# A decoder layer's cross-attention stage: the row maxima one chunk sooner, the out-projections and transposes between other steps

**Profile.** The page is one execution under the profiler, slowest core; times in us unless marked ns, Lnnn a source line. Parts: engine busy times, 40 slices in busy tenths (PEclk is TensorE's granted clock), DMA queues, the critical chain, the costliest instruction groups (busy, mean ns, idle before and its releaser), DMA issues.

```text
span 840.8 us, 12763 instructions
## 1 busy us (share of the span) xinstructions
PE 748.8 (89%) x3844; PEld 389.3 (46%) x3877; DVE 459.4 (55%) x963; ACT 311.2 (37%) x478; POOL 181.2 (22%) x204
## 2 busy tenths in 40 slices
PE   5977699999899999888897799999999999999992
PEld 2633143433333334254442256656555666666551
DVE  2637698998898883352475433155212333333266
ACT  1522046656556656632354433221112222222131
POOL 5423021222122132221011100003761000000472
PEclk9989599999999999999999899999999999999997
DMA  9473735246245202214011149401221222222243
GB/s 269 159 172 94 177 57 118 53 85 120 53 84 119 50 13 46 48 44 151 3 27 30 24 142 349 135 1 38 100 76 44 88 87 87 87 87 76 81 126 113
DMA packets 79440, 78.03 MB, mean 93 GB/s; under 512 B 33486, under 2 KB 71195, under 8 KB 77851
## 3 DMA queue, kind: packets, MB, share of 16 engines
q1 hardware_dynamic: 69676, 60.75, 27.4%
q10 hardware_dynamic: 6648, 8.34, 3.3%
q0 software_dynamic: 3072, 8.39, 3.1%
HBM read 47.05 MB, written 25.03 MB: 86 GB/s over the span
## 4 chain that ended last, share of the span: by engine, by line
PE 65%; DVE 14%; issue 8%; POOL 4%; DMA 4%; ACT 3%; SPq 1%; DVEq 0%; another core or an unknown queue 0%; ACTq 0%; POOLq 0%
PE PS L1224 10%; PE PS L1297 10%; DVE tops L1429 7%; PE PS L977 6%; PE PS L1233 5%; PE PS L1316 5%; PE PS L964 5%; PE PS L918 5%; PE PS L1091 4%; POOL region_r L678 3%; PE PS L936 3%; PE PS L1121 2%; PE PS L1105 2%; PE PS L1062 2%; PE PS L1131 1%
## 5 line engine op out<-in xcount | busy, mean ns | idle before, releaser
L1429 DVE TENSOR_REDUCE tops<-PS 128x1 f32<-128x512 f32 (+3 forms) x304 | 180.7, 650 | 26.2 <-PE PS L922 14.1
L745 ACT ACTIVATE region_r<-PS 128x1024 f32<-128x1024 f32 (+2 forms) x192 | 145.1, 809 | 102.8 <-PE PS L964 102.5
L918 PE MATMUL PS<-region_r 96*128 96x128 bf16 (+3 forms) x576 | 111.5, 285 | 13.9 <-DVE tops L1429 12.2
L1224 PE MATMUL PS<-feat_b,region_s 128*128 128x512 f32 x256 | 118.0, 607 | 0.5 <-DVE region_m L1819 0.5
L964 PE MATMUL PS<-region_r 128*128 128x512 bf16 (+3 forms) x374 | 87.2, 328 | 9.6 <-DMA region_r<-region_r 4.5
L918 PEld LDWEIGHTS PS<-region_r 96*128 96x128 bf16 x576 | 44.8, 100 | 97.4 <-DVE tops L1429 78.6
L1297 PE MATMUL PS<-region_r,region_m 128*128 x188 | 88.7, 594 | 0.4 <-ACT region_m L858 0.4
L977 PE MATMUL PS<-region_r 128*32 128x512 f32 (+3 forms) x768 | 82.3, 503 | 7.2 <-DVE region_s L1505 6.3
L613 POOL TENSOR_SCALAR_AFFINE_SELECT region_r<-region_r 128x512 f32<-128x512 f32 x64 | 40.8, 637 | 179.3 <-ACT region_r L745 179.3
L1224 PEld LDWEIGHTS PS<-feat_b,region_s 128*128 128x128 f32 x256 | 49.5, 195 | 51.9 <-issue 49.8
L1759 DVE TENSOR_TENSOR region_w<-region_m,PS 128x512 f32<-128x512 f32 x32 | 22.0, 687 | 85.9 <-PE PS L1224 72.7
(11 more groups left out here) (143 smaller groups left out, 871.4 us busy)
## 6 DMA issues: line engine op xcount, KB each, us to landing
region_r<-in_rw_dram SPq DMA_DIRECT2D x12, 1024.0 KB, 12.1
slots_x_d<-ntop SPq DMA_DIRECT2D x8, 768.0 KB, 4.5
region_m<-slots_x_d SPq DMA_DIRECT2D x47, 128.0 KB, 2.0
slots_y_d<-region_m SPq DMA_DIRECT2D x47, 128.0 KB, 1.7
q_parts_d<-region_m SPq DMA_DIRECT2D x8, 384.0 KB, 2.5
k_parts_d<-region_m SPq DMA_DIRECT2D x8, 384.0 KB, 2.6
region_r<-q_parts_d SPq DMA_DIRECT2D x8, 384.0 KB, 5.0
region_r<-k_parts_d SPq DMA_DIRECT2D x8, 384.0 KB, 7.4
```

Source lines behind the costliest of these rows:

```text
L745: act.activation(probs[:, st % A.slots, 2 * hp:2 * hp + 2, q0:CH], PS[:, 2 + 2 * hp:4 + 2 * hp, q0:CH], ACT.Exp, scale=SCALE).then_inc(s.e ...
L918: mm = pe.matmul(bank[:, a * w:(a + 1) * w], q_st[0:STACK, p, h0 + a, i * P:(i + 1) * P], k_st[0:STACK, p, h0 + a, k0:k0 + w], start=(a == ...
L1224: mm = pe.matmul(PS[:, 2 * (h % 2) + w, :], ws[:, k, h * P:(h + 1) * P], feat_b[:, k, n * CH:(n + 1) * CH], start=(k == 0), stop=(k == KD ...
L1429: v.tensor_reduce(tops[:, h0:h0 + nh, i, kc], PS[:, banks[k % len(banks)], 0:nh * w].rearrange("p (a w) -> p a w", a=nh), AX.X, ALU.max).t ...
```

**Starting point.**

| | before |
|---|---|
| median of 3 runs | 843.52 us (841.39 to 847.26) |
| profiled execution | 842.62 us |
| its span | 840.8 us |
| TensorE busy (matmul) | 748.8 us, 89% |
| VectorE busy | 459.4 us, 55% |
| ScalarE busy | 311.2 us, 37% |
| GpSimd busy | 181.2 us, 22% |
| chain that ended last, TensorE's share | 65% |
| chain that ended last, VectorE's share | 14% |

**Task.**

```python
x = _layernorm(x + self_attention(x))
qm, km, vm = heads(x @ Wq.T + bq), heads(ctx @ Wk.T + bk), heads(ctx @ Wv.T + bv)
scores = einsum('bnlh,bnph->bnlp', qm, km) / sqrt(16)
scores = where(mask, scores, -1e8)
out = einsum('bnlp,bnph->bnlh', softmax(scores), vm)
x = _layernorm(x + out @ Wo.T + bo)
logits = x @ router_w
```

**Patch.** No operation is added or removed. The max units of chunks 0 to 2 (24) now lie between the projections of chunks 2 and 3, three behind each projection; before, those of chunks 0 and 1 (16) lay there, two behind each. Those of chunk 3 (8) lie in the first four steps; before, those of chunks 2 and 3 lay in the first eight. Transposes of chunks 2 and 3 are issued inside the projections of chunks 1 and 2. The out-projections of the self-attention's last two chunks lie ahead of the projections of chunks 0 and 1; before, both lay behind those of chunk 0. The cross out-projections of chunks 0 and 1, the transposes of chunk 0 and its routing lie between the last eight steps; before, they stood ahead of step 8, behind step 11 and behind step 15. ScalarE's, VectorE's and the DMA queue's orders follow.

```diff
 store_cross_tops(1)
+store_cross_tops(2)
 give_cross_output(0)
-store_cross_tops(2)
+store_cross_tops(3)
 give_cross_output(1)
-store_cross_tops(3)
 give_cross_output(2)
...
         act.activation(feat_b[:, k, n * CH:(n + 1) * CH], PS[:, bank + k, :], ACT.Copy).then_inc(g.turned_taken, 1)
-def take_queries(n):
-    for g in range(NG):
+def take_queries(n, gs=range(NG)):
+    for g in gs:
         act.wait_ge(cs.projected, NG * n + g + 1)
...
                        ACT.Exp, scale=SCALE).then_inc(cs.exp_done, 1)
-def take_logits(n):
+def take_logits(n, bank=4):
     act.wait_ge(logits_ready, n + 1)
-    act.activation(scores[:, TPC * n:TPC * (n + 1), :], PS[:, 4, 0:TPC * NE].rearrange("p (t e) -> p t e", e=NE),
+    act.activation(scores[:, TPC * n:TPC * (n + 1), :], PS[:, bank, 0:TPC * NE].rearrange("p (t e) -> p t e", e=NE),
                    ACT.Copy).then_inc(logits_taken, 1)
...
 take_turned(n1, 0)
-take_queries(0)
 act.wait_ge(ss.values_done, SELF.slots + SELF.ns * NN)
 act.dma_start(kv_copy, kv).then_inc(kv_in, 16)
+take_queries(0, (0, 1))
 norm(n1, 2)
+take_queries(0, (2, 3))
 take_turned(n1, 1)
+take_queries(1, (0, 1))
+take_turned(n1, 2)
 norm(n1, 3)
-take_queries(1)
+take_queries(1, (2, 3))
 for c in range(CPB):
...
 act.dma_start(sw3_s, sw3.rearrange("(k p) n -> p k n", p=P)).then_inc(shared_w_in, 16)
-take_turned(n1, 2)
-take_queries(2)
+take_queries(2, (0, 1))
+take_turned(n1, 3)
+take_queries(2, (2, 3))
 take_cross_tops(0)
-take_turned(n1, 3)
 take_queries(3)
...
     cross_exponentials(0, g)
-cross_exponentials(1, 0)
-cross_exponentials(1, 1)
-take_cross_tops(2)
-cross_exponentials(1, 2)
-cross_exponentials(1, 3)
-take_cross_tops(3)
+    if g == 1:
+        take_cross_tops(2)
+for g in range(NG):
+    cross_exponentials(1, g)
+    if g == 0:
+        take_cross_tops(3)
 for g in range(NG):
     cross_exponentials(2, g)
-norm(n2, 0)
+    if g == 2:
+        norm(n2, 0)
 for g in range(NG):
     cross_exponentials(3, g)
+    if g == 1:
+        take_turned(n2, 0)
+    elif g == 2:
+        take_logits(0, 7)
 norm(n2, 1)
-take_turned(n2, 0, 4)
-take_logits(0)
 shared_silu(0, 0)
...
         pe.wait_ge(cs.queries_taken, NG * n + g - 1)
+    if n == NCH - 1 and g == 1:
+        pe.wait_ge(cs.tops_taken, 1)
     for k in range(KD):
...
     mm.then_inc(cs.values_done, 1)
-def route(n):
+def route(n, bank=4):
     pe.wait_ge(n2.turned_taken, KD * (n + 1))
...
         for k in range(KD):
-            mm = pe.matmul(PS[:, 4, t * NE:(t + 1) * NE], feat_b[:, k, (TPC * n + t) * P:(TPC * n + t + 1) * P], router_s[:, k, :],
+            mm = pe.matmul(PS[:, bank, t * NE:(t + 1) * NE], feat_b[:, k, (TPC * n + t) * P:(TPC * n + t + 1) * P], router_s[:, k, :],
                            start=(k == 0), stop=(k == KD - 1))
...
 turn(n1, 0)
+pe.wait_ge(ss.exp_done, 2 * SELF.ns * NN)
+out_projection(n1, 2, wo_s, ss.o_stored[0], S_OUT * (NN + 1), 2)
 pe.wait_ge(n1.turned_taken, KD)
...
     project_queries(0, g)
-out_projection(n1, 2, wo_s, ss.o_stored[0], S_OUT * (NN + 1))
-out_projection(n1, 3, wo_s, ss.o_stored[1], S_OUT * (NN + 1))
-pe.wait_ge(n1.added, NT)
 turn(n1, 1)
+out_projection(n1, 3, wo_s, ss.o_stored[1], S_OUT * (NN + 1), 2)
 pe.wait_ge(n1.turned_taken, 2 * KD)
...
     project_queries(1, g)
-pe.wait_ge(ss.exp_done, 2 * SELF.ns * NN)
+    if g == 1:
+        turn(n1, 2)
+early = [(n, g, v) for n in range(NCH - 1) for g in range(NG) for v in range(2)]
+pe.wait_ge(n1.added, NT)
 pe.wait_ge(k2_step, 1 + GH)
-for n in range(CPB):
-    turn(n1, CPB + n)
-    pe.wait_ge(n1.turned_taken, KD * (CPB + n + 1))
-    if n:
-        pe.wait_ge(cs.tops_taken, n)
+for n in range(CPB, NCH):
+    pe.wait_ge(n1.turned_taken, KD * (n + 1))
     for g in range(NG):
-        project_queries(CPB + n, g)
-        for v in range(2):
-            cross_unit(n, g, v, 2 + 2 * v, 2)
-    pe.wait_ge(cs.queries_taken, NG * (CPB + n + 1))
-    turn_cross_tops(n)
+        project_queries(n, g)
+        if n == CPB and g == 1:
+            turn(n1, NCH - 1)
+        at = 3 * (NG * (n - CPB) + g)
+        for un, ug, v in early[at:at + 3]:
+            cross_unit(un, ug, v, 2 + 2 * v, 2)
+    pe.wait_ge(cs.queries_taken, NG * (n + 1))
+    turn_cross_tops(n - CPB)
 pe.wait_ge(kv_in, 16)
-for n in range(CPB):
+pe.wait_ge(cs.unit_taken, 2 * NG * (NCH - 1))
+for n in range(NCH):
     pe.wait_ge(cs.top_rows_in[n], 16 * GH)
...
         cross_scores(n, g)
-        cross_unit(CPB + n, g, 0, 0, 1)
+        if n == 0:
+            cross_unit(NCH - 1, g, 0, 0, 1)
         if n or g:
             cross_values(*divmod(NG * n + g - 1, NG))
-        cross_unit(CPB + n, g, 1, 0, 1)
-        if n and g == 1:
+        if n == 0:
+            cross_unit(NCH - 1, g, 1, 0, 1)
+        if (n, g) == (0, 1):
             pe.wait_ge(cs.tops_taken, 2)
             turn_cross_tops(2)
-cross_values(1, NG - 1)
-pe.wait_ge(cs.unit_taken, 2 * NG * NCH)
-out_projection(n2, 0, wxo_s, oxT_in[0], X_OUT)
-pe.wait_ge(cs.tops_taken, 3)
-turn_cross_tops(3)
-for n in range(CPB, NCH):
-    pe.wait_ge(cs.top_rows_in[n], 16 * GH)
-    for g in range(NG):
-        cross_scores(n, g)
-        if g:
-            cross_values(n, g - 1)
-    cross_values(n, NG - 1)
-    if n == CPB:
-        out_projection(n2, 1, wxo_s, oxT_in[1], X_OUT)
+        elif (n, g) == (1, 0):
+            pe.wait_ge(cs.tops_taken, 3)
+            turn_cross_tops(3)
+        elif (n, g) == (2, 0):
+            out_projection(n2, 0, wxo_s, oxT_in[0], X_OUT)
+        elif (n, g) == (3, 0):
+            out_projection(n2, 1, wxo_s, oxT_in[1], X_OUT)
+        elif (n, g) == (3, 1):
+            pe.wait_ge(n2.added, 2 * TPC)
+            turn(n2, 0)
+        elif (n, g) == (3, 2):
+            pe.wait_ge(cs.tops_taken, NCH)
+            route(0, 7)
+cross_values(NCH - 1, NG - 1)
 pe.wait_ge(cs.exp_done, 2 * NG * NCH)
-turn(n2, 0, 4)
-route(0)
 def count_tokens():
...
 pe.wait_ge(cs.o_taken, NG * NCH)
-pe.wait_ge(cs.tops_taken, NCH)
+pe.wait_ge(logits_taken, 1)
 shared_step(0, 0)
 shared_step(0, 1)
-pe.wait_ge(logits_taken, 1)
 out_projection(n2, 2, wxo_s, oxT_in[2], X_OUT, 4)
...
         give_cross_output(e - 1)
-def cross_output_first(n, g):
-    if g:
-        cross_output_turn(NG * n + g)
-    else:
-        take_cross_output(NG * n)
-    if g == NG - 1:
-        give_cross_output(NG * n + g)
 def add_cross(n, bank=0):
...
 v.wait_ge(zeroed, 16 * NN)
-add_block(n1, 2)
-add_block(n1, 3)
+add_block(n1, 2, 2)
 normalise(n1, 2)
+add_block(n1, 3, 2)
 normalise(n1, 3)
-for n in range(CPB):
+for n in range(NCH - 1):
     for g in range(NG):
         take_cross_units(n, g, 2, 2)
-for n in range(CPB):
-    for g in range(NG):
-        take_cross_units(CPB + n, g, 0, 0)
-        if n or g:
-            cross_output_turn(NG * n + g - 1)
-cross_output_turn(2 * NG - 1)
-give_cross_output(2 * NG - 1)
-add_cross(0)
-for g in range(NG):
-    cross_output_first(2, g)
-normalise(n2, 0)
-add_cross(1)
-for g in range(NG):
-    cross_output_first(3, g)
+for e in range(NG * NCH + 1):
+    if e < NG:
+        take_cross_units(NCH - 1, e, 0, 0)
+    if e:
+        cross_output_turn(e - 1)
+    if e == 2 * NG:
+        add_cross(0)
+    elif e == 2 * NG + 2:
+        normalise(n2, 0)
+    elif e == 3 * NG:
+        add_cross(1)
+give_cross_output(NG * NCH - 1)
 steps = 0
```

**Forecast.** The prediction took TensorE, the long pole but not full, to bound the cross-attention stage, so only its idle time could be won. Front 3, middle -2, tail 12, shared expert's start 2: 15 us, 843.5 to 828 us, range 819 to 836.

**Effect.** The kernel now needs 1.6% less time.

| | before | after |
|---|---|---|
| median | 844.92 us (4 runs, 841.39 to 847.26) | 831.37 us (4 runs, 830.37 to 831.85) |
| profiled execution / its span | 842.62 / 840.8 us | 831.32 / 829.6 us |
| TensorE busy (matmul) | 748.8 us | 747.8 us |
| ratio after to before | | 0.9842, 95% interval 0.9813 to 0.9870 |

The kernel takes 13.5 us less. TensorE's work is the same, so what went is time in which it stood still, waited inside a group of matmuls, or ran at half its clock. Four landmarks of TensorE's timeline cut the stage: the transposes of chunk 0, the first max unit, the first cross out-projection, and the shared expert's first matmul.

What follows compares the result with a forecast made beforehand.

Steps and rivals of the forecast that it cites:

- The matmuls stay: Cross-attention stage: matmuls keep number and shape, only TensorE's idle time is won, and an earlier stage end reaches the kernel's end.
- Front, 3 us of its 4.8 idle: Start of the stage, 33.0 us: moved out-projections and transposes fill TensorE's waits for copies, winning 3 of 4.8 us idle.
- Middle, a loss of 2 us: Max units moved from steps to between projections: 7.6 us saved, against 5.3, 3.2 and 1 spent; a loss of 2.
- 7.6 saved in four steps without units: Middle: steps carrying two max units took 4.2 us each, without them 2.3; four steps lose theirs, saving 7.6.
- 9.5 spent where the units went: Middle: eight units between projections cost 5.3 us, third-unit waits 3.2, and the hand-over to the first scores 1.
- The wait of the third unit: Middle, between projections: the third of every three max units waits about 0.4 us for a reduce, eight times, 3.2 us.
- Tail, 12 us: Last eight steps, 45.0 us: gains from filled idle time, 4 us from stretched score groups and 2 from clock, 12 in all.
- 6 of idle: Tail: out-projections fill score-exponential waits; of 10.3 us idle, 4 stay for two VectorE waits and one ScalarE table exchange.
- 4 of stretched score groups: Tail: score groups stretched by waits from 1.3 to 2.0 us should give 4 us more.
- 2 of clock: Tail: the granted clock, 0.92 before, should give 2 us if TensorE is denser.
- 2 more at the shared expert's start: Behind the tail: starting the shared weights' matmuls at full clock gives perhaps 2 us.
- It ends not faster: Last eight steps: VectorE's adds and ScalarE's table exchanges hold up each by 2.4 us, 19 us lost, 847 us.

**Why the prediction was right.**

The stage has three stretches here: the front, from the transposes of chunk 0 to the first max unit; the middle, to the first cross out-projection; and the tail, to the shared expert's first matmul.

The main cause of the 13.5 us is that the out-projections, transposes and routing of the cross stage's first chunks were put between its last eight steps, where TensorE had stood idle for exponentials and adds: 9.8 us of idle time there before, 4.4 after. With that alone put back, the kernel took 845.4 us, 1.0004 of the kernel before: all of the gain was lost. The second cause is the front: with the self-attention's out-projections and the transposes put back to their old places alone, it took 0.9932 of before, where the changed kernel takes 0.9842 and, measured again, 0.9855. The third part, the max units one chunk sooner, gives nothing: with it alone put back the kernel took 0.9823. The parts do not add up: beside the changed kernel's second ratio (0.9855, 12.2 us) the tail is worth 12.6 us, the front 6.5 and the units -2.7, together 16.4. Each ratio is uncertain by 0.003 to 0.005, some 2.5 to 4 us, and the parts act on each other: with the old tail behind the new front and the sooner units, a wait of 2.80 us stood ahead of the first out-projection, where the kernel before had 1.60.

Point by point:

- *The matmuls stay, only TensorE's idle time can be won, and an earlier end of the stage reaches the end.* Right. TensorE was busy for 748.8 us before and 747.8 after; the routed part starts 13.2 us earlier, and the medians differ by 13.5.
- *Front, 3 us of its 4.8 idle.* Right in mechanism, too small: 5.7 us. Idle fell from 4.8 to 0.2, and the rest lies in TensorE's busy time. The adds and the copies for which the prediction kept 1.8 us back were covered wholly, since the next chunk's work stood behind them.
- *Middle, a loss of 2 us: 7.6 saved in four steps without units, 9.5 spent where the units went.* The total came, 2.5, and by luck: both halves were smaller. The projections with their units took 7.4 us more, and the steps only 4.9 less, since they now hold the scores of step 8 (1.90 us), which the sum left out; without these they saved 6.8, and the loss is some 0.6. The wait of the third unit was said to be 0.4 eight times. The profile shows 0.47 us idle, but it was worth more: with a third pair of banks a projection with its units took 3.68 us in the place of 4.42, 0.74 less, and the middle 4.4 us less: 60.9 us, beside 62.0 with the units put back. So what the units' part lost, it lost by having two pairs of banks for three units.
- *Tail, 12 us: 6 of idle, 4 of stretched score groups, 2 of clock; and 2 more at the shared expert's start.* The idle fell from 9.8 to 4.4, about as said, though what stayed is another set: no wait for VectorE's adds, 1.95 us for the exchange of tables, and 2.2 at the end of the last step. The eight score groups took 14.4 us before, and 12.6 and 11.7 in the changed kernel's two profiles: 2 to 3 of the 4. The step that failed is the clock: that a denser TensorE would give back 2 us in the tail and 2 behind it. The start of the shared expert did come: its first 16 matmuls took 8.81 us before and 7.1 after, in each of the six profiles with the new tail. But falls came elsewhere. The kernel before has one in the tail and two in the shared expert; the changed kernel's first profile one and one, its second none and three, so two or three are left of three. The granted clock over the tail was 0.92 before, and 0.90 and 1.00 after. The tail then took 35.3 or 32.8 us, and the shared expert's stretch behind it 145.9 or 149.3. Together they take 181.2 and 182.1 us, beside 191.3 before: 9 to 10 us won in the place of 14, some of it the scores of step 8 that left the tail. In these two profiles, what the clock gives in one of the two stretches it takes back in the other.
- *It ends not faster if VectorE's adds and ScalarE's exchange of tables hold up each of the last eight steps by 2.4 us.* It did not come: one step of the eight waited 1.95 us for the exchange. Without the exchange (the kernel left out a square root) it took 0.9823 of before, within the interval of the changed kernel, and its tail and shared expert together 181.5 us: what the exchange costs the end is too small to be told from noise here.

So the sum of 15 us came near 13.5 with two errors that offset: 2.7 too little in the front, 4 to 5 too much in the tail and behind it, most of it clock. That the total fits is in part luck. What is not settled is what decides where the clock falls. In the six profiles with the new tail, two have a fall inside the tail, one in the shared expert and a shared expert of 145.9 us; four have none in the tail, three in the shared expert and one of 149.3 to 151.0 us; six profiles are too few to say whether the one keeps the others away.

**What to carry to other kernels.**

Where two engines hand work to and fro in short steps, look for independent work of the same engine that stands in a block before or behind, and put it into the steps; price it by the idle time of those steps and a part of what their stretched groups could give, and price what the clock may give back at nothing. When more items are put between two others, count the buffers: three units on two pairs of banks cost 0.74 us a round, and a third pair, which lay free but for one chunk's transposes, took 5.2 us off the whole. Put back each part of a many-part change alone: here one part carried it, one added to it, and one lengthened its stretch by 3.4 us.

**What the runs showed of the hardware.**

The granted clock falls to half after the same instructions in one execution and not in another. Ahead of the second chunk's shared matmuls in the changed kernel TensorE waits 0.74 us, then does 16 narrow matmuls of the routing, and then eight matmuls that take 3.68 us; in the second profile of the same kernel the same wait and the same routing are followed by 5.38 us for the same eight (granted clock 0.64 from 496 to 500 us, 1.00 in the first profile from 499 to 503):

```profile
497.71 1.96 PE L1148 MATMUL PS<-router_s,feat_b 128*128 128x16 f32 x16 [0.74 <-ACT feat_b L762]
499.52 3.68 PE L1235 MATMUL PS<-feat_b,region_s 128*128 128x512 f32 x8
```

```profile
494.91 1.96 PE L1148 MATMUL PS<-router_s,feat_b 128*128 128x16 f32 x16 [0.74 <-ACT feat_b L762]
496.71 5.38 PE L1235 MATMUL PS<-feat_b,region_s 128*128 128x512 f32 x8
```

So a difference of one to three such falls, 1.7 us each, between two single profiles of this kernel says nothing about an edit. The Trainium skill ("TensorE: Matmul & The Clock Gate", section "What's actually happening") says of the rise of the clock behind a kernel's start that its place depends on how the monitor happens to stand when the first matmul comes, and differs from run to run of one kernel. The two profiles of the changed kernel, 0.90 and 1.00 over the same tail, show a like difference at falls in the middle of a kernel.

An exchange of ScalarE's tables cost here what the loads lasted, and no more. ScalarE's timeline of the changed kernel:

```profile
450.77 1.93 ACT L781 ACTIVATE region_r<-PS 77x1024 f32<-77x1024 f32 x2 [0.33 <-PE PS L1129]
452.71 1.28 ACT L736 ACT_TABLE_LOAD   x1
454.01 0.30 ACT L736 ACTIVATE std<-mean_var,eps_s 128x4 f32<-128x4 f32 x1
454.32 1.28 ACT L781 ACT_TABLE_LOAD   x1
455.62 1.93 ACT L781 ACTIVATE region_r<-PS 77x1024 f32<-77x1024 f32 x2
```

From the end of one exponential to the start of the next there are 2.9 us: two loads of 1.28 and the square roots of 0.30. The Trainium skill ("ScalarE: Activation LUTs", section "What ACT_TABLE_LOAD costs") gives 1283 ns for a load, which this trace shows too, and a drain of about 1.4 us with each, of which nothing is seen here.
